# GpSimd in place of ScalarE for the rounded copy of each feed-forward tile

### What is the reference?

```python
def _swiglu(x, gate_w, hidden_w, out_w, out_b):
    return jax.nn.silu(x @ gate_w.T) * (x @ hidden_w.T) @ out_w.T + out_b
...
return x + f_alpha * _swiglu(_ada_rmsnorm(x, t, ffn_gamma_w, ffn_beta_w), gate_w, hidden_w, out_w, out_b)
```

### What was edited?

For b < 3 the copy `hh` is made by GpSimd, just before it makes the remainder of the same tile; ScalarE keeps the copies of b = 3. VectorE now waits for its own last `hf` in every stage before it writes `gp` again; before, it did so in the stage without attention alone.

```diff
@@ ScalarE @@
             for slot in range(EARLY, SLOTS):
                 if pairs and slot < PAIRS:
                     pair_out(i, slot)
-                if ffn and pairs and slot in (EARLY + 1, EARLY + 2):
-                    hidden_high(b, TILE_AT[slot - 1])
                 if pairs and EARLY < slot <= EARLY + 2:
                     shifted_q(i, slot - 2)
...
-                if ffn and pairs and slot in TILE_AT and slot > EARLY + 1:
-                    hidden_high(b, TILE_AT[slot])
                 if ffn and not pairs and slot in TILE_AT and slot > EARLY:
                     hidden_high(b, TILE_AT[slot] - 1)
@@ VectorE @@
                     dve.wait_ge(s["th_ready"], at(b, FT, f + 1))
-                    if not pairs:
+                    if f > 0:
 
                         dve.wait_ge(s["hf_ready"], at(b, FT, f))
@@ GpSimd @@
         def hidden_lo(b, f):
 
+            if b < SEQS - 1:
+                pool.wait_ge(s["hf_ready"], at(b, FT, f + 1))
+                pool.tensor_copy(hh[:, f, :], hf[:, f % 2, :]).then_inc(s["hh_ready"], 1)
             pool.wait_ge(s["hh_ready"], at(b, FT, f + 1))
             pool.tensor_tensor(hl[:, f, :], hf[:, f % 2, :], hh[:, f, :], ALU.subtract).then_inc(s["hl_ready"], 1)
```

### What did one profiled run look like?

How to read it: one execution, slowest core, us unless ns; L and a number is a source line. 1 busy time by engine, 2 the same in 40 slices (tenths; PEclk the granted TensorE clock), 3 DMA queues, 4 the chain that set the end, 5 groups by cost and what they waited for, 6 DMA issues and landing times.

```text
span 310.4 us, 5367 instructions; the slowest of 8 cores (304.5 to 310.4 us)
## 1 busy us (share of the span) xinstructions
PE 270.7 (87%) x2048; PEld 207.9 (67%) x2048; DVE 190.4 (61%) x396; ACT 170.1 (55%) x355; POOL 92.0 (30%) x102
## 2 busy tenths in 40 slices
PE   2458888769299998999998999999899999999994
PEld 0315444237167686887787888878678977899872
DVE  6466866355156892745899436388953337883475
ACT  2522475442456787556785775667837354645423
POOL 5101004196011299812021631210204121344200
PEclk9999999599859999999999999999979999999999
DMA  6999989999827100121000001200000003000000
GB/s 144 341 305 345 342 251 340 342 337 289 251 87 247 54 0 2 38 83 18 1 2 0 36 2 34 53 1 0 3 0 2 0 2 102 2 0 1 2 34 34
DMA packets 10709, 32.04 MB, mean 103 GB/s; under 512 B 1330, under 2 KB 5235, under 8 KB 8124
## 3 DMA queue, kind: packets, MB, share of 16 engines
q1 hardware_dynamic: 10454, 31.62, 32.3%
q10 hardware_dynamic: 230, 0.08, 0.2%
HBM read 29.58 MB, written 2.11 MB: 102 GB/s over the span
## 4 chain that ended last, share of the span: by engine, by line
PE 57%; DMA 19%; DVE 9%; ACT 4%; SPq 3%; POOL 3%; issue 2%; DVEq 0%
PE M L450 17%; DMA hload<-in_hyper 9%; DMA wout_in<-in_wout 7%; PE ST L450 5%; PE TB L439 5%; PE OB L450 3%; DMA rows_scratch<-rows 3%; PE S L488 3%; PE OB L535 2%; PE TB L476 2%; PE OB L439 2%; SPq L329 2%; PE ST L519 2%; PE M L582 2%; PE S L439 2%
## 5 line engine op out<-in xcount | busy, mean ns | idle before, releaser
L1404 DVE TENSOR_REDUCE mx<-S 128x4 f32<-128x1024 f32 x32 | 39.0, 1220 | 17.0 <-PE S L488 16.9
L1829 POOL TENSOR_TENSOR hl<-hf,hh 128x256 fp32r<-128x256 f32 x32 | 26.3, 821 | 76.4 <-ACT hh L1054 76.1
L1135 ACT ACTIVATE probs<-ST 128x1024 f32<-128x1024 f32 x32 | 32.9, 1029 | 1.7 <-PE ST L519 1.1
L450 PE MATMUL M<-bh,wgh_hi 128*128 128x256 f32 x96 | 28.3, 316 | 0.0
L582 PE MATMUL M<-hload,cond 128*32 128x512 f32 x128 | 19.7, 690 | 7.3 <-DMA hload<-in_hyper 7.3
L450 PE MATMUL M<-bh,wgh_lo 128*128 128x256 f32 x96 | 25.6, 288 | 0.0
L488 PE MATMUL S<-kq_t 64*128 64x256 f32 x128 | 16.3, 334 | 9.0 <-ACT kq_t L1037 6.9
L1037 ACT CAST kq_t<-TB 128x512 fp32r<-128x512 f32 x32 | 18.7, 586 | 9.1 <-PE TB L476 9.1
L450 PEld LDWEIGHTS M<-bh,wgh_hi 128*128 128x128 f32 x96 | 18.8, 195 | 4.2 <-issue 1.7
L1597 DVE SCALAR_TENSOR_TENSOR gp<-th,M 128x256 f32<-128x256 f32 x24 | 10.1, 420 | 18.2 <-ACT th L1117 18.2
L488 PEld LDWEIGHTS S<-kq_t 64*128 64x128 f32 x128 | 10.5, 198 | 15.3 <-ACT kq_t L1037 10.3
(11 more groups left out here) (289 smaller groups left out, 768.7 us busy)
## 6 DMA issues: line engine op xcount, KB each, us to landing
hload<-in_hyper SPq DMA_DIRECT2D x16, 1024.0 KB, 16.6
wgh_in<-in_wgh SPq DMA_DIRECT2D x2, 1024.0 KB, 17.3
wup_in<-in_wup SPq DMA_DIRECT2D x2, 1024.0 KB, 5.4
xin<-in_x SPq DMA_DIRECT2D x4, 256.0 KB, 9.0
wdn<-in_wdn SPq DMA_DIRECT2D x1, 1024.0 KB, 14.5
hyp_scratch<-hout SPq DMA_DIRECT2D x16, 64.0 KB, 8.4
wout_in<-in_wout SPq DMA_DIRECT2D x1, 1024.0 KB, 22.3
frow<-rows_scratch SPq DMA_DIRECT2D x4, 256.0 KB, 3.7
```

Of the source, the lines that this page charges most:

```text
L450: mm = pe.matmul(out, left(x, k), right(y, k), start=(step == 0 and k == 0 and n == 0), stop=(step == 1 and k == chunks - 1 and n == len(p ...
L1135: A(probs[:, p % P_BUFS, :, :, :].rearrange("p h k q -> p (h k q)"), ST[:, :, :].rearrange("p h n -> p (h n)"), ACT.Exp, scale=SCORE_SCALE ...
L1404: dve.tensor_reduce(mx[:, :, 2 * p:2 * p + 2], S[:, :, :].rearrange("p h (t n) -> p t h n", t=T), AX.X, ALU.max).then_inc(s["max_ready"], 1)
L1829: pool.tensor_tensor(hl[:, f, :], hf[:, f % 2, :], hh[:, f, :], ALU.subtract).then_inc(s["hl_ready"], 1)
```

### How long did it take before?

| what | before |
|---|---|
| median of 3 runs | 311.88 us |
| profiled execution, its own time | 312.21 us |
| span of its slowest core (core 0) | 310.4 us (all cores 304.5 to 310.4) |
| busy TensorE, VectorE, ScalarE, GpSimd | 87%, 61%, 55%, 30% of the span |
| chain that ended last: TensorE, DMA, VectorE, ScalarE, GpSimd | 57%, 19%, 9%, 4%, 3% |
| `hh` copy on ScalarE (L1054) | 32 times, 13.0 us, 407 ns each |
| `hl` subtraction on GpSimd (L1829) | 32 times, 26.3 us, 821 ns each |
| idle GpSimd before L1829, ended by the `hh` copy | 76.1 us |
| TensorE L439 waiting for `hl` | 1.5 us, two waits in the whole span |

### What did the forecast say?

The prediction took GpSimd's full queue in the first stage, with TensorE without slack behind it, as the bound: 311.9 us + 2.7 for five copies - 0.3 from ScalarE's freed turns = 314.3 us, range 312.3 to 316.2 us.

### Did it help?

New time over old: 1.0084, so slower.

The kernel after takes 314.52 us, the median of 11 runs (312.79 to 317.21); the kernel before, run beside it, 312.93 us (310.25 to 314.03). The ratio is 1.0084, 95% interval 1.0046 to 1.0123: slower by 2.6 us (1.4 to 3.8), as 0.0084 of 312.93 us.

What follows compares the result with a forecast made beforehand.

Steps and rivals of the forecast that it cites:

- GpSimd's queue sets the end in the first stage: First stage, 111.73 to 123.14 us: GpSimd stops for only 0.17 us, TensorE waits 1.17 and 0.31 us for its remainders.
- 2.9 us for five copies, less 0.17 us that GpSimd no longer waits: First stage, tiles 3 to 7: five GpSimd copies at 0.58 us each, about 2.7 us reaching the end.
- 0.08 us for the hand-over: GpSimd's wait on its own copy's result before the subtraction, 0.08 us added to each copy's estimated 0.5 us.
- ScalarE's freed turns give back 0.3 us: Path of the attention scores: taking 24 copies, 9.8 us in all, off ScalarE returns perhaps 0.3 us.
- The second and third stage gain or lose a few tenths: Second stage: GpSimd's copy fits its last subtraction's 1.30 us wait for ScalarE; this stage and the third change by tenths.

### Why was the prediction right, and where its terms were off?

The prediction was 314.3 us, slower by 2.4; measured were 314.52 us, slower by 2.6 (1.4 to 3.8). The main cause of the measured loss is GpSimd's queue in the first of the three stages, where that engine also makes low parts of a weight: five copies in a stretch without slack make the last remainder come 2.1 us later (16.15 us instead of 14.04 from its input work to the last `hl`), and TensorE waits for it. With these five copies alone returned to ScalarE that stretch took 14.03 us and the kernel 0.9954 of the time before; with all copies left on GpSimd but the weight's low parts moved behind the last tile it took 0.9945.

- "GpSimd's queue sets the end in the first stage": right. TensorE's waits for remainders there grew from 1.5 to 3.3 us on core 0.
- "2.9 us for five copies, less 0.17 us that GpSimd no longer waits": the mechanism was right and the term too large. The copy was priced at 0.5 us between a fill's rate and a two-operand subtraction; it takes 0.397. The 0.08 us for the hand-over was right. Five times 0.48 less 0.17 is 2.2 us; measured were 2.1.
- "ScalarE's freed turns give back 0.3 us": 0.43 us, all of it in the first stage, where the copy of tile 2 stood between an exponential and the next transposed keys. With the copies of the first stage back on ScalarE and those of the second and third on GpSimd, the first stage took 59.7 us as before, and the second took 59.7 us as well.
- "The second and third stage gain or lose a few tenths", with TensorE nearly without a gap in them: the second didn't move (59.7 us), and TensorE is busy 63.8 of the 65 us from 150 us on (core 0, after). In the third, at full clock, the last remainder comes 25.4 to 25.5 us after the first `hf`, before and after (after, on the one core whose clock didn't fall). What ScalarE gave back there went into another wait: TensorE's wait of 0.54 us for transposed keys is gone, and its next one, for VectorE's maximum of the scores, grew from 1.24 to 1.69 us.
- What the prediction lacked: TensorE's clock. The added wait left TensorE idle for 2.2 us, and behind it the granted clock fell to 0.50, the lower of its two levels (1.2 of 2.4 GHz), on 5 of 8 cores; on those the first stage took 0.4 to 1.9 us more. The Trainium skill's page "TensorE: Matmul & The Clock Gate", Part 1, says that the array's clock is gated to half when the engine has been idle; the trace agrees on these 5 cores, with 0.50 after the wait, while on the other 3 the clock stayed at 1.00 behind the same wait.

So the path was right, but that the sum came so near is in part luck: two errors offset each other. At full clock the first stage is 1.7 us longer (61.4 for 59.7; 2.1 less 0.4), less than the 2.4 forecast. With the falls, which the prediction did not have, the mean of the eight cores is 61.9, 2.2 longer.

One part stays open. In the third stage of the traced execution the clock fell on 3 cores before and on 7 after, about 1.5 us each, or 0.75 us on the mean core. The copies of that stage are not shown to be the cause, and the other runs speak against them. In three kernels that also have them on GpSimd, but no late remainders in the first stage, it fell on 4 of 8 (first stage's copies on ScalarE), 4 (low parts of the weight moved behind) and 2 (last five copies of the first stage on ScalarE); with the third stage's copies on ScalarE and the first stage's on GpSimd, on 5. The granted clock, averaged over all cores of the runs that give the ratios and uncertain by about 0.001, says the same: 0.9739 with the copies of the second and third stages on GpSimd and 0.9735 before, but 0.9695 with the first stage's copies alone there and 0.9681 after. Why the traced execution after has 7 falls isn't known; one traced execution of each kernel can't tell a chance count from an effect.

### What carries over to other kernels?

An engine that is 30% busy over the whole program can be the one without slack in one stage. Before work is moved onto it, look at its timeline in every stage that gets the work and at the wait of the engine behind it. Where the queue was full here, moving work without a near deadline behind the work that is waited for gained more than taking the new work away (57.8 us against 59.3 for the stage); the two together weren't measured. A wait of TensorE may also cost the clock behind it: count it on every core.

### What did the runs show of the hardware?

- A GpSimd copy of 128x256 fp32 to fp32r takes 0.397 us, the subtraction with two operands of the same size 0.72 to 0.74 us where nothing stretches it. The Trainium skill's page "GPSIMD Engine Reference", section 3.1, gives about 1.8 cycles per element at 1.2 GHz as the best case for a tight loop, which makes an estimate of 0.38 us for 256 elements; the copy's 0.397 us agrees with it.
- GpSimd's operations stretch beside some of VectorE's. The subtraction that started at 111.21 us took 1.60 us instead of 0.73, while VectorE made a low part of another weight from two tiles in SBUF. The timeline of VectorE after, core 0, has it, and the next such low part:

```profile
110.92 1.29 DVE L1354 TENSOR_TENSOR wout_lo<-wout_in,wout_hi 128x1024 fp32r<-128x1024 f32 x1
...
113.25 1.79 DVE L1354 TENSOR_TENSOR wout_lo<-wout_in,wout_hi 128x1024 fp32r<-128x1024 f32 x1
```

The first ran until 112.21 us. The second started just behind a subtraction on GpSimd (113.23 us), which took its usual 0.73 us; this time VectorE's operation took longer, 1.79 us instead of 1.29, and GpSimd's low part of `wup`, started at 113.92 us beside it, took 2.27 us instead of 1.28. The Trainium skill's page "SBUF — State Buffer", section "Who interferes with whom", says that a VectorE instruction with two SBUF inputs contends with a GpSimd instruction that reads SBUF; the trace agrees, with 1.60 us beside 0.73 and 2.27 us beside 1.28.
- The same wait of TensorE is followed by a fall of its clock on some cores and not on others. The wait of 2.2 us in the first stage was followed by one on cores 1, 3, 5, 6 and 7 after, and on cores 0, 1, 2 and 7 with the first stage's copies alone on GpSimd; with waits up to 1.2 us there (before, and with tiles 3 to 7 on ScalarE) it fell on none of 8. Length alone doesn't decide: in the third stage a wait of 1.24 us was followed by a fall on 3 of 8 cores before, and one of 1.68 us on 2 of 8 with tiles 3 to 7 of the first stage on ScalarE. The cost of a fall differs too, from 0.4 to 2.0 us of the first stage.
